# First loads of the routing stage issued at the end of the first attention's queue, into buffers that both stages keep

**Profiler page.** One profiled execution on the slowest core, in us unless ns is written; L12 is line 12 of the kernel. 1 busy time (PEld: TensorE's weight loads), 2 busy tenths in 40 slices (PEclk: granted clock), 3 DMA queues, 4 the chain that ended last, 5 costly groups with the idle time before them and its releaser, 6 DMA issues. The chain is left out here.

```text
span 2484.6 us, 46624 instructions
## 1 busy us (share of the span) xinstructions
PE 2172.1 (87%) x13540; PEld 1873.8 (75%) x13540; DVE 1856.9 (75%) x3416; ACT 1536.8 (62%) x2731; POOL 416.7 (17%) x465
## 2 busy tenths in 40 slices
PE   7599899899996767999999999978879989992787
PEld 6488687687785657999999999966667777772665
DVE  5799899899996566667767767734377778873887
ACT  3399799798894326666666666633368778872121
POOL 1230030300001002100010110023023333333200
PEclk9799999999998878999999999988889999995888
DMA  7621222212114746657656666636555544525100
GB/s 248 227 73 39 68 72 56 65 40 63 43 39 127 254 162 223 243 204 248 244 200 241 234 214 231 240 103 213 204 136 130 123 121 119 132 64 190 51 9 17
DMA packets 228494, 354.70 MB, mean 143 GB/s; under 512 B 79110, under 2 KB 137242, under 8 KB 228300
## 3 DMA queue, kind: packets, MB, share of 16 engines
q1 hardware_dynamic: 211388, 311.10, 39.3%
q0 software_dynamic: 9232, 28.83, 3.5%
q10 hardware_dynamic: 7680, 12.59, 2.1%
HBM read 271.47 MB, written 76.62 MB: 140 GB/s over the span
## 5 line engine op out<-in xcount | busy, mean ns | idle before, releaser
L1002 DVE TENSOR_TENSOR a_pt_lo<-a_t,a_pt_hi 128x512 fp32r<-128x512 f32 x768 | 501.8, 685 | 102.2 <-ACT a_pt_hi L896 82.8
L896 ACT ACTIVATE a_pt_hi<-a_t 128x512 fp32r<-128x512 f32 x768 | 432.1, 598 | 134.7 <-PE a_t L816 81.2
L816 PE MATMUL a_t<-a_ident,a_p 128*128 128x128 f32 x3072 | 433.1, 280 | 31.7 <-DVE a_pt_lo L1002 30.5
L889 ACT ACTIVATE a_p<-a_s,a_nmax 128x1024 f32<-128x1024 f32 x384 | 428.6, 1116 | 44.0 <-DVE a_nmax L994 34.0
L816 PEld LDWEIGHTS a_t<-a_ident,a_p 128*128 128x128 f32 x3072 | 359.8, 142 | 119.7 <-DVE a_pt_lo L1002 47.8
L1938 DVE TENSOR_TENSOR e_w_lo<-e_raw,e_w_hi 128x1024 fp32r<-128x1024 f32 x276 | 325.0, 1227 | 36.4 <-ACT e_w_hi L1833 36.1
L829 PE MATMUL a_o<-a_pt_hi,a_vz 128*128 128x512 f32 x768 | 340.6, 444 | 10.4 <-issue 8.2
L994 DVE CUSTOM_DVE_ANT_0 a_s<-a_s,a_bias 128x1024 f32<-128x1024 f32 x256 | 312.9, 1223 | 5.1 <-PE a_s L805 3.6
L805 PE MATMUL a_s<-a_ks,a_qs 128*128 128x512 f32 x768 | 271.1, 408 | 43.8 <-DMA a_ks<-k0s 20.6
L830 PE MATMUL a_o<-a_pt_lo,a_vz 128*128 128x512 f32 x768 | 305.2, 397 | 0.0
L1833 ACT ACTIVATE e_w_hi<-e_raw 128x1024 fp32r<-128x1024 f32 x276 | 276.4, 1085 | 27.7 <-DMA e_raw<-in_L_ffn_W_dram 14.4
(11 more groups left out here) (380 smaller groups left out, 4197.7 us busy)
## 6 DMA issues: line engine op xcount, KB each, us to landing
e_raw<-in_L_ffn_W_dram SPq DMA_DIRECT2D x276, 512.0 KB, 5.6
a_ks<-k1s SPq DMA_DIRECT2D x64, 256.0 KB
a_ks<-k0s SPq DMA_DIRECT2D x192, 64.0 KB
k1s<-r_k_hi SPq DMA_DIRECT2D x8, 1024.0 KB, 4.3
k1s<-r_k_lo SPq DMA_DIRECT2D x8, 1024.0 KB, 7.3
v1s<-g_v_st SPq DMA_DIRECT2D x8, 1024.0 KB, 5.1
a_qs<-q1s SPq DMA_DIRECT2D x64, 128.0 KB
a_kl<-k1s SPq DMA_DIRECT2D x32, 256.0 KB
```

The source lines that it names most:

```text
L816: ins = pe.transpose(t_ps[t % 2][:, u * P:(u + 1) * P], p[j % NP][:, u, t * P:(t + 1) * P], ident[:])
L889: act.activation(p[j % NP][:, t, :], s_ps[t % 2][:], ACT.Exp, bias=nmax[:, jb, t:t + 1], scale=-1.0, accum_out=sums[:, jb, t:t + 1]).then_ ...
L896: act.activation(pt_hi[t % NB4][:], t_ps[t % 2][:], ACT.Copy).then_inc(hi_moved.sem, 1)
L1002: dve.tensor_tensor(pt_lo[t % NB4][:], t_ps[t % 2][:], pt_hi[t % NB4][:].bitcast(F32), ALU.subtract).then_inc(lo_moved.sem, 1)
```

**Timings so far.**

| what | value |
|---|---|
| median of 3 runs | 2481.31 us (2477.48 to 2483.58) |
| the profiled execution's own time | 2486.6 us |
| its span | 2484.6 us |
| PE busy | 2172.1 us (87%) |
| PEld busy | 1873.8 us (75%) |
| DVE busy | 1856.9 us (75%) |
| ACT busy | 1536.8 us (62%) |
| POOL busy | 416.7 us (17%) |
| DMA | 354.70 MB, mean 143 GB/s |

**Task.**

```python
def _L0_xattn_ref(q, k, v, mask, wq, bq, wk, bk, wv, bv, wo, bo):   # 16 heads of 16
    scores = jnp.einsum('bhqd,bhkd->bhqk', query, key) * scale
    scores = jnp.where(mask == 0, -jnp.inf, scores)
    out = jnp.einsum('bhqk,bhkd->bhqd', _softmax(scores), value)
    return out @ wo + bo

def _L0_ffn_ref(x, expert_tokens, W1, b1, W2, b2, W3, b3):          # 8 experts, top 2
    scores = jnp.einsum('bnd,ed->bne', x, expert_tokens)
    _, topk_idx = jax.lax.top_k(scores, TOP_K)
    ...

x = x + jnp.tanh(g_xattn[0]) * _L0_xattn_ref(_layernorm(x), ctx, ctx, mask, ...)
x = x + jnp.tanh(g_ffn[0]) * _L0_ffn_ref(_layernorm(x), ...)
x = x + jnp.tanh(g_xattn[1]) * _L1_xattn_ref(_layernorm(x), ctx, mask1, ...)
x = x + jnp.tanh(g_ffn[1]) * _L1_ffn_ref(_layernorm(x), ...)
```

**Modification.** The function of an attention stage now only notes its arguments; the second attention still runs at once, the first is run from the routing stage's function. That function first opens a space r_first with the buffers of the first loads (weights, two small rows, first context rows, both parts of the first batch's output) and their semaphores, then runs the attention, then the routing stage. At the end of its program in the attention, SyncE waits for the last stores of the output and issues the seven loads. The routing stage has these buffers and semaphores handed in and no longer issues the seven loads. The space r_first ends after the routing stage's own, with a semaphore clear and a barrier of its own.

```diff
+    LATER[tag] = (nc, tag, heads, dh, q_s, k_s, v_s, o_s, bias_s, null_s, null_kv)
+    if null_kv is not None:
+        attend(*LATER[tag])
+
+def attend(nc, tag, heads, dh, q_s, k_s, v_s, o_s, bias_s, null_s=None, null_kv=None, ahead=None):
@@ SyncE's program of the attention, at its end
+            if ahead:
+                for i in range(2):
+                    stored[i].wait(sync, 32 * groups // 2)
+                ahead(sync)
@@ routing stage
+    with Space(nc, "r_first") as early:
+        w_raw, wk_raw = early.sb("w_raw", [P, KC, D]), early.sb("wk_raw", [P, KC, I1])
+        bo_row, g_raw = early.sb("bo_row", [P, D]), early.sb("g_raw", [P, 1])
+        rows0, ot0, ot20 = early.sb("rows0", [P, QT, D]), early.sb("ot0", [P, KC, NT]), early.sb("ot2_0", [P, KC, NT])
+        wo_loaded, wk_loaded, loaded = early.sem("wo_loaded"), early.sem("wk_loaded"), early.sem("loaded")
+        rows_first, o_first = early.sem("rows_first"), early.sem("o_first")
+
+        def ahead(sync):
+            sync.dma_start(rows0[:], ctx[0, 0:NT, :].rearrange("(s p) d -> p s d", p=P)).then_inc(rows_first, 16)
+            for piece, to in enumerate((ot0, ot20)):
+                sync.dma_start(to[:], o0s[0, piece].rearrange("(c p) t -> p c t", p=P)).then_inc(o_first, 16)
+            sync.dma_start(w_raw[:], wo.rearrange("(c p) n -> p c n", p=P)).then_inc(wo_loaded, 16)
+            sync.dma_start(wk_raw[:], wkv[:, 0:I1].rearrange("(c p) n -> p c n", p=P)).then_inc(wk_loaded, 16)
+            sync.dma_start(bo_row[:], row_of(bo, D)).then_inc(loaded, 16)
+            sync.dma_start(g_raw[:], row_of(gate, 2)[:, 0:1]).then_inc(loaded, 16)
+
+        attend(*LATER["a0"], ahead)
+        route(nc, x, o0s, tokens, b1, b2, x1s, bias_s, w_raw, wk_raw, bo_row, g_raw, rows0, ot0, ot20,
+              wo_loaded, wk_loaded, loaded, rows_first, o_first)
@@ SyncE's program of the routing stage
-            load_rows(0)
-            load_o(0)
-            sync.dma_start(w_raw[:], wo.rearrange("(c p) n -> p c n", p=P)).then_inc(wo_loaded, 16)
-            sync.dma_start(wk_raw[:], wkv[:, 0:I1].rearrange("(c p) n -> p c n", p=P)).then_inc(wk_loaded, 16)
-            sync.dma_start(bo_row[:], row_of(bo, D)).then_inc(loaded, 16)
-            sync.dma_start(g_raw[:], row_of(gate, 2)[:, 0:1]).then_inc(loaded, 16)
             load_x(0)
             load_o(1)
```

More of the change, by code:

```diff
@@ L1102, in stage_route, with route @@
     pos, tile_i, list_i = kept("pos", [P, TOP, NB], I32), kept("tile_i", [P, J], I32), kept("list_i", [P, SB], I32)
+    with Space(nc, "r_first") as early:
[15 more added lines that the diff above has]
+              wo_loaded, wk_loaded, loaded, rows_first, o_first)
+def route(nc, x, o0s, tokens, b1, b2, x1s, bias_s, w_raw, wk_raw, bo_row, g_raw, rows0, ot0, ot20,
+          wo_loaded, wk_loaded, loaded, rows_first, o_first):
+    ctx, k1s, xns = LATER["ctx"], LATER["k1s"], LATER["xns"]
+    pos, tile_i, list_i = LATER["pos"], LATER["tile_i"], LATER["list_i"]
     with Space(nc, "r") as sp:
-        w_raw = sp.sb("w_raw", [P, KC, D])
         w_hi, w_lo = sp.sb("w_hi", [P, KC, D], F32R), sp.sb("w_lo", [P, KC, D], F32R)
-        wk_raw = sp.sb("wk_raw", [P, KC, I1])
         wk_hi, wk_lo = sp.sb("wk_hi", [P, KC, I1], F32R), sp.sb("wk_lo", [P, KC, I1], F32R)
-        bo_row, tanh_g, g_raw = sp.sb("bo_row", [P, D]), sp.sb("tanh_g", [P, 1]), sp.sb("g_raw", [P, 1])
+        tanh_g = sp.sb("tanh_g", [P, 1])
         eps, ident, ones, tri = (sp.sb("eps", [P, 1]), sp.sb("ident", [P, P]), sp.sb("ones", [P, P]),
@@ L1119, in stage_route @@
         xn = sp.sb("xn", [P, NB, D])
-        ot = [sp.sb(f"ot{i}", [P, KC, NT]) for i in range(2)]
-        ot2 = [sp.sb(f"ot2_{i}", [P, KC, NT]) for i in range(2)]
+        ot, ot2 = [ot0, sp.sb("ot1", [P, KC, NT])], [ot20, sp.sb("ot2_1", [P, KC, NT])]
         ot_hi, ot_lo = sp.sb("ot_hi", [P, KC, NT], F32R), sp.sb("ot_lo", [P, KC, NT], F32R)
@@ L1143, in stage_route @@
         at_low, at_high = sp.sb("at_low", [P, TOP * NB, P], F32R), sp.sb("at_high", [P, TOP * NB, SB], F32R)
-        rows = [sp.sb(f"rows{i}", [P, QT, D]) for i in range(2)]
+        rows = [rows0, sp.sb("rows1", [P, QT, D])]
         t_hi = [sp.sb(f"t_hi{i}", [P, KC, NT], F32R) for i in range(2)]
@@ L1161, in stage_route @@
         assert QT * E + 2 * NB * E + SB <= NT and BC[2] + KC * E <= NT
-        wo_loaded = sp.sem("wo_loaded")
-        loaded, x_loaded, made = sp.sem("loaded"), [sp.sem(f"x_loaded{b}") for b in range(B)], sp.sem("made")
-        o_loaded = [sp.sem(f"o_loaded{i}") for i in range(2)]
+        x_loaded, made = [sp.sem(f"x_loaded{b}") for b in range(B)], sp.sem("made")
+        o_loaded = [o_first, sp.sem("o_loaded1")]
         w_hi_ready, w_ready = sp.sem("w_hi_ready"), sp.sem("w_ready")
-        wk_loaded, wk_hi_ready, wk_ready = sp.sem("wk_loaded"), sp.sem("wk_hi_ready"), sp.sem("wk_ready")
+        wk_hi_ready, wk_ready = sp.sem("wk_hi_ready"), sp.sem("wk_ready")
         o_whole = sp.sem("o_whole")
@@ L1176, in stage_route @@
         x1_ready = sp.sem("x1_ready")
-        rows_loaded = [sp.sem(f"rows_loaded{i}") for i in range(2)]
+        rows_loaded = [rows_first, sp.sem("rows_loaded1")]
         u_full, u_hi, u_lo = sp.sem("u_full"), sp.sem("u_hi"), sp.sem("u_lo")
```

**Outcome.** Run time stayed within half a per cent, down by 0.34%.

The changed kernel took 2472.49 us (median of 8 runs, 2468.05 to 2476.99) against 2480.10 us for the kernel before (8 runs, 2477.48 to 2483.58). The ratio is 0.9966 with a 95% interval of 0.9953 to 0.9979: faster by 0.34%, where a change of 0.02% had been forecast, and outside the range of 2474 to 2488 us.

A forecast was written before the change was run, and what follows sets the result against it. The prediction took latency of stores, the boundary and loads to bound the kernel at the seam. Earlier loads (-1.5 us) plus one more space exit (+1 us) gave -0.5 us: 2481 us, range 2474 to 2488 us.

The forecast's parts named there:

- wait for the last stores of the attention: Seam between first attention and routing stage: seven loads start before the boundary instead of after it, behind the last stores.
- 1.7 us earlier: At the first seam: a boundary with no store to wait for costs 1.7 us, so loads can start that much earlier.
- 3.5 us of issuing: SyncE's queue ahead of the boundary: issuing the seven loads takes 3.5 us, and engines can't pass until it is done.
- the prediction's sum: Whole kernel: -1.5 us from earlier loads plus 1 us for one more exit of a space, -0.5 us in all.
- 1.5 foreseen: Routing stage: gain of 1.5 us in the sum, the last small load landing 1 to 1.7 us before 799.16.
- up to 2 had been foreseen: Routing stage: merge of the attention's output and the projection behind it (794.80) come earlier by up to 2 us.
- the last small load: Routing stage: the stage waits for the last of its small loads until 799.16; it would land 1 to 1.7 us earlier.
- The second exit: End of the routing stage: one more space exit, a semaphore clear and a barrier, at most 1.7 us, taken as 1.

**Why the prediction was wrong.**

**The cause.** The seven loads, 2,432 KB by their issues in the trace, were taken out of the routing stage's head altogether. They are issued 41 us before the stage starts and move while the attention computes, so nothing of their latency, transfer or issuing stands in the stage. From the last stores of the attention to the stage's first residual add (the projected output added to x) it took 23.69 and 23.84 us in two traces before, and 17.89 and 17.76 us changed. With the wait lengthened so that the loads go out after the attention's last stores, it took 22.03 us, and the kernel 2481.29 us, ratio 0.9988; with the loads put back at the stage's head, 23.55 us and ratio 0.9996 (0.9982 to 1.0010). So the 5.8 us at the head come from the time at which the loads are issued.

**The step that failed.** The prediction took the loads to wait for the last stores of the attention, so that they would start only 1.7 us earlier, near 781.3, and their 3.5 us of issuing would hold up the boundary. The wait counts the stores of one batch, since the loads read only that batch's output; in the attention's last batch it is long met, and SyncE issues the loads as soon as it has issued its own last ones. Two numbers in the sources, `32 * groups // 2` in the new wait and `32 * B * groups // 2` in the attention's own, say this, and the trace of the kernel before had SyncE's last loads of the attention 38 us ahead of the last stores at 778.98:

```profile
740.73 1.28 SPq L751 DMA_DIRECT2D a_ks<-k0s  x3
```

In the changed kernel the loads went out at 738.34, and from the last stores' issue to the stage's first issue it took 4.06 us as before.

**The sums that followed from it.** For the kernel that it assumed, the prediction's sum came out, but in part by luck. Built so, with the wait for all the stores, the loads went out 2.97 us behind the last stores' issue, 1.09 us earlier than before and not 1.7, and the stage's first issue came 3.80 us later (3.5 foreseen). The head was 1.66 us shorter (1.5 foreseen), but only 0.79 us of it lay ahead of the projection, where up to 2 had been foreseen; the other 0.87 lay behind its start (7.00 us to the residual add against 7.87), where TensorE's mean granted clock was 0.75 of 2.4 GHz and not 0.63. The prediction had no such term. It also took the stage to wait for the last small load, until the tanh of the gate at 799.16. In that trace TensorE was busy without a gap from 794.80 to 802.67, so its work was not held up by that load. The second exit, of the space that holds the kept buffers, was put at 1 us and costs 0.37 (2.06 us from the end of the routing stage's last cast to the experts' first issue, 1.69 before).

**What nobody pays.** The attention isn't slower for the 2.4 MB that pass beside it. These are the windows of the changed kernel from the first of the seven issues on, where the DMA engines go up to 395 GB/s:

```profile
738.34:742.34 4.00, 4.00 (x27) 3.44 (x26) 4.00 (x8) 3.84 (x9) 0.00 (x0) 1.00 0.72 205
742.34:746.34 4.00, 4.00 (x27) 3.34 (x27) 4.00 (x7) 3.77 (x8) 0.00 (x0) 1.00 1.05 395
```

Behind the length of a window stand the busy times and instructions of TensorE, its weight loads, VectorE, ScalarE and GpSimd, then TensorE's granted clock, the DMA engines' share and GB/s. TensorE and VectorE are busy throughout, and the granted clock stays at its upper level, 2.4 GHz. From SyncE's last key loads of the attention to the last stores it is 38.29 us (736.79 to 775.08), and 38.25 before (740.73 to 778.98). The Trainium skill, "DMA: Bandwidth & Descriptors", section "Rules for kernel authors", advises to issue a DMA early, compute, and wait on its semaphore late, so that its fixed cost overlaps. The trace agrees, and here the transfers overlap as well.

**Where the 5.8 us come from.** 5.31 us lie ahead of the projection, which started 11.76 us after the stage's first issue and now starts 6.45 us after it; the other 0.49 us lie between it and the residual add (7.87 and 7.38 us), where TensorE's mean granted clock was 0.63 and is 0.69 of 2.4 GHz. This last part is partly scatter: with the loads put back it was 7.48 us too.

The projection waits for two things. One is the merge on GpSimd, which adds the two parts of the output. The other is the transposes of the context rows, since ScalarE converts their result ahead of the weight and the output. The merge, in this order in the kernel before, in the changed one, with the context rows alone loaded ahead, and with all but the rows loaded ahead:

```profile
789.96 2.35 POOL L1195 TENSOR_TENSOR r_ot<-r_ot,r_ot 128x1024 f32<-128x1024 f32 x1 [6.00 <-DMA r_ot<-o0s]
...
780.03 2.35 POOL L1227 TENSOR_TENSOR r_first_ot<-r_first_ot,r_first_ot 128x1024 f32<-128x1024 f32 x1
...
785.99 2.34 POOL L1230 TENSOR_TENSOR r_first_ot<-r_first_ot,r_first_ot 128x1024 f32<-128x1024 f32 x1 [4.09 <-DMA r_first_ot<-o0s]
...
782.72 2.34 POOL L1230 TENSOR_TENSOR r_first_ot<-r_first_ot,r_first_ot 128x1024 f32<-128x1024 f32 x1
```

In the five traces in which the merge waited for its load, the projection started 4.83 to 4.85 us after the merge's start. In the three others it started 5.44 to 5.47 us after the first transpose. In all eight the later of these two times is the projection's start. After the stage's first issue the merge started at 6.92 us before and the first transpose at 4.29; changed, both start within 1 us. With the rows alone ahead the merge still started at 5.01, so the projection came only 1.9 us sooner, and TensorE then waited for the small loads queued behind the large ones: 0.87 us gained (ratio 0.9983, 0.9969 to 0.9998). With all but the rows ahead the first transpose still started at 4.27: 2.07 us gained (ratio 0.9991, 0.9977 to 1.0006). That is why the two halves give 2.94 us and both together 5.80.

**What stays open.** The stage's head less the exit gives 5.80 - 0.37 = 5.4 us, a ratio of 0.9978. The measured ratios were 0.9966 (0.9953 to 0.9979) and, once more, 0.9973 (0.9960 to 0.9987), and the quotients of the medians 0.9969 and 0.9981. Both intervals hold 0.9978, but the ratios lie 1 to 3 us further down. Two differences outside the head are on record. The time of an execution is longer than the span of its profile by 1.70 to 1.81 us in 64 executions of the changed kernel and its variants, the one with the loads put back included, and by 1.98 to 2.12 us in 80 of the kernel before: 0.29 us less in the mean, which the prediction didn't have and whose cause is not known. And from GpSimd's first work in the first attention to its last stores it took 680.31 and 682.17 us in the two traces before, but 678.45 to 680.10 us in the six of the changed kernel and its variants. The two traced executions of the kernel before were 6.5 and 7.0 us slower than the median of their runs, the six others by at most 2.3, so this may be scatter. The later stages overlap: the second attention took 447.3 and 445.3 us in the two traces before, and 443.4 to 445.7 in the six. Whether more than the head and the 0.29 us is gained isn't settled.

**What to carry to other kernels.**

Look in the trace for the time at which the queue that issues loads falls idle while the computing engines still work: in this kernel, loads of the next stage that were issued there cost nothing. Check that the wait in front of them counts only what they read, for when it counted everything the gain fell from 5.8 to 1.7 us. Move all the loads that meet at the first join, or what is left behind holds it back. Judge a change of a quarter of a per cent by the time between two anchors of one stage, here repeatable within 0.2 us, since the spans of single executions scatter by ten.

**What the runs showed of the hardware.**

SyncE took longer to issue the same load when much was under way. The three small loads (expert tokens and two bias rows) took 0.37, 0.55 and 0.60 us to issue in the changed kernel, but 1.27, 1.12 and 1.07 behind the seven loads before:

```profile
788.18 1.27 SPq L1256 DMA_DIRECT2D r_tok_raw<-L_ffn_expert_tokens_dram  x1
789.50 1.12 SPq L1257 DMA_DIRECT2D r_b1rows<-in_L_ffn_b_dram  x1
790.66 1.07 SPq L1258 DMA_DIRECT2D r_b2rows<-in_L_ffn_b_dram  x1
```

In the changed kernel:

```profile
780.63 0.37 SPq L1282 DMA_DIRECT2D r_tok_raw<-L_ffn_expert_tokens_dram  x1
781.04 0.55 SPq L1283 DMA_DIRECT2D r_b1rows<-in_L_ffn_b_dram  x1
781.63 0.60 SPq L1284 DMA_DIRECT2D r_b2rows<-in_L_ffn_b_dram  x1
```

An issue is thus no fixed cost in these traces, and with much under way a small load was late twice, in its issue and in its landing. The tanh of the gate on ScalarE, which waits for the last of them, started 8.50 us after the start of that load's issue before and 5.71 changed; after the stage's first issue that is 16.12 us before and 8.20 changed.
